# Dummy matmuls on TensorE in the picks of the middle stage and ahead of the first tile of a level

### Which function is being tuned?

```
def _moe_level(x, Wr, W1, b1, W2, b2, k):
    probs = softmax(einsum('bsd,de->bse', x, Wr))
    _, top_idx = top_k(probs, k)
    dispatch = one_hot(top_idx, E).sum(axis=-2)
    xm = x[:, :, None, :] * dispatch[..., None]
    h = relu(einsum('bsed,edf->bsef', xm, W1) + b1)
    y = einsum('bsef,efd->bsed', h, W2) + b2
    return sum(y * probs[..., None], axis=2)

x = x + gnn(layernorm(x), adj, W, b)              # x: 2048 x 256
h0 = moe_level(layernorm(x), ..., k=2)            # 4 experts, 256 -> 1024 -> 256
x = x + moe_level(h0, ..., k=2)                   # 8 experts
```

### Which lines change?

TensorE's program gets a function that multiplies zeros by an identity into a bank that nothing reads at that time (`PM`, 512 columns). It is called twelve times over in the middle stage, behind the logits that the picks start from, and nine times over ahead of a level's first tile, once all scattered rows have landed.

```
                         if new and old:
                             route_logits_pe(pe, 1, G - 1, q - 2, GB - 1)
+                            pe.wait_ge(level_scales, 2)
+                            stay_awake(12)
                     if b >= 2 and new:
                         route_t_pe(pe, q - 1, b - 1)
                         route_logits_pe(pe, 1, G, q - 2, b - 2)
...
+            def stay_awake(n):
+
+                for _ in range(n):
+                    pe.matmul(PM[:, :], ident16[:, :], zeros[:, :], start=True, stop=True)
...
                     pe.wait_ge(x1_made, NB)
                 else:
                     pe.wait_ge(xr_made, 2 * NB)
+                for b in range(GB):
+                    pe.wait_ge(rows_sent[b], 2 * 16 * NG * (l + 1))
+                stay_awake(9)
```

### What did one profiled run look like?

The page is one execution under the profiler, slowest core; times in us unless marked ns, Lnnn a source line. Parts: engine busy times, 40 slices in busy tenths (PEclk is TensorE's granted clock), DMA queues, the critical chain, the costliest instruction groups (busy, mean ns, idle before and its releaser), DMA issues. The chain is left out here.

```text
span 848.6 us, 20575 instructions
## 1 busy us (share of the span) xinstructions
PE 692.6 (82%) x5784; PEld 593.3 (70%) x5785; DVE 499.7 (59%) x1279; ACT 432.6 (51%) x724; POOL 280.3 (33%) x443
## 2 busy tenths in 40 slices
PE   5676698988249999999997675089999999999951
PEld 4555597877138888888886454068888888888840
DVE  4789737567635777775554587346774444444418
ACT  6789424333336888874442223068865444444500
POOL 5466132565721232232223046402222222222210
PEclk9899799988559999999999555579999999999985
DMA  9775054356335354532211512556522221222426
GB/s 282 230 238 208 22 172 144 82 187 174 100 95 151 104 143 143 146 102 52 52 45 38 199 54 91 162 132 151 149 51 51 50 50 50 50 50 50 137 91 233
DMA packets 106047, 99.89 MB, mean 118 GB/s; under 512 B 67009, under 2 KB 91266, under 8 KB 103746
## 3 DMA queue, kind: packets, MB, share of 16 engines
q1 hardware_dynamic: 95602, 73.62, 30.4%
q0 software_dynamic: 7968, 21.80, 7.4%
q10 hardware_dynamic: 2416, 3.70, 1.4%
HBM read 60.25 MB, written 30.47 MB: 107 GB/s over the span
## 5 line engine op out<-in xcount | busy, mean ns | idle before, releaser
L1041 ACT ACTIVATE U<-Z,tprm 128x256 f32<-128x256 f32 x352 | 178.7, 558 | 204.2 <-PE Z L1441 155.7
L1439 PE MATMUL Z<-xT,R 128*128 128x256 f16 x704 | 194.8, 277 | 44.0 <-DMA xT<-arena 42.1
L924 POOL DMA_INDIRECT ys<-yout,yid x88 | 85.8, 975 | 336.9 <-DVE yout L1206 306.7
L1231 DVE TENSOR_TENSOR rows<-U 128x512 f16<-128x512 f32 x176 | 122.1, 694 | 126.8 <-ACT U L1047 123.4
L1440 PE MATMUL Z<-xT,R 128*128 128x256 f16 x704 | 194.8, 277 | 0.0
L1441 PE MATMUL Z<-xT,R 128*128 128x256 f16 x704 | 194.7, 277 | 0.0
L1453 PE MATMUL Y<-R,U 128*128 x704 | 192.5, 273 | 2.3 <-DVE yout L1206 2.3
L1454 PE MATMUL Y<-R,U 128*128 x704 | 192.5, 273 | 0.0
L1455 PE MATMUL Y<-R,rows 128*128 x704 | 192.3, 273 | 0.0
L1439 PEld LDWEIGHTS Z<-xT,R 128*128 x704 | 70.6, 100 | 57.2 <-issue 48.0
L1366 PE MATMUL Y<-U,R 128*128 128x256 f16 x256 | 74.4, 291 | 3.8 <-DVE U L1149 3.8
(11 more groups left out here) (226 smaller groups left out, 1036.2 us busy)
## 6 DMA issues: line engine op xcount, KB each, us to landing
stage<-in_L_ffn_W_dram SPq DMA_DIRECT2D x24, 1024.0 KB
stage<-in_adj_dram SPq DMA_DIRECT2D x8, 1024.0 KB, 5.7
U<-in_adj_dram SPq DMA_DIRECT2D x8, 1024.0 KB, 5.5
R<-ys SPq DMA_DIRECT2D x16, 512.0 KB, 6.8
yout<-in_x_dram SPq DMA_DIRECT2D x18, 128.0 KB, 2.1
x_dram<-yout SPq DMA_DIRECT2D x16, 128.0 KB, 2.6
pad_rows<-zeros SPq DMA_DIRECT2D x8, 256.0 KB, 5.3
R<-x_dram SPq DMA_DIRECT2D x1, 2048.0 KB, 9.7
```

The lines of the kernel that those rows point to most:

```text
L924: pool.indirect_dma_start(ys[l], bass.IndirectOffsetOnAxis(ap=yid[:, h, i:i + 1], axis=0), yout[:, h, i, :], None).then_inc(y_sent[h], 16)
L1041: act.activation(hid[:, c, :], Z[:, c, :], ACT.Relu, bias=tprm[:, h, 2 + c:3 + c], scale=tprm[:, h, 0:1]).then_inc(hid_made, 1)
L1231: dve.tensor_tensor(hid_lo[:, h, 2 * q:2 * q + 2, :], hid[:, 2 * q:2 * q + 2, :], hid_hi[:, h, 2 * q:2 * q + 2, :], ALU.subtract).then_inc ...
L1439: pe.matmul(Z[:, c, :], hi, xT[:, h, k, :], start=(k == 0), stop=False)
```

### How long did it take before?

| what | value |
|---|---|
| median of 3 runs | 850.03 us (846.08 to 851.3) |
| the profiled execution's own time | 850.73 us |
| its span in the trace | 848.6 us |
| TensorE (PE) busy | 692.6 us, 82% |
| VectorE (DVE) busy | 499.7 us, 59% |
| ScalarE (ACT) busy | 432.6 us, 51% |
| GpSimd (POOL) busy | 280.3 us, 33% |

### What was expected?

The prediction took VectorE to pace the middle stage. Level starts at -3 us and the middle stage at +1 gave -2 us, from 850.03 to 848.0 us, range 843.0 to 853.0.

### Did it help?

New time over old: 0.997, so close to no change.

The changed kernel takes 846.39 us (median of 20 runs, 843.98 to 849.17) against 849.24 us before (20 runs, 845.74 to 851.93): ratio 0.997, 95% interval 0.9957 to 0.9983. The forecast was 848.0, from a time before of 850.03. The profiled execution took 844.55 us, with a span of 842.4 us.

What follows compares the result with a forecast made beforehand.

Steps and rivals of the forecast that it cites:

- Level 0, forecast as 2 us back of 2.9: Level 0's first tile: 27 slow matmuls cost 2.9 us in all; dummies ahead were to take 2 us back.
- the two to four microseconds forecast: First tile of a level: the clock was to rise two to four microseconds earlier with dummies ahead of it.
- Nine dummies fit in the load's time: Level starts: nine dummies, 3.8 us at the lower clock, fit the some 4.3 us before the first product, delaying nothing.
- Level 1, forecast as 1 us: Level 1's first tile: 1 us gained, with a 2.11 us wait following behind ScalarE's square of the next weights.
- a cost of 0.5 us in each of three groups: Middle stage: twelve dummies stand ahead of the next correction and place counts, costing 0.5 us a group, +1.5 us.
- 0.5 back at the last logits: End of the middle stage: the last logits were to give back 0.5 us.
- this case: Middle stage: the clock rises among the dummies, the products behind them halve and the loss nearly vanishes.
- +1 us: Middle stage in sum: +1.5 us for three groups and -0.5 for the last logits.
- That VectorE paces the stage: Middle stage: VectorE, 11.23 busy of 13.5 us, paces the group, so a faster TensorE gives little back.
- -3 and +1: Both level starts together -3 us (2 at level 0, 1 at level 1); middle stage +1 us.

### Why was the prediction right in its sum, and which of its terms were off?

The cause of the measured outcome (849.24 to 846.39 us, ratio 0.997) is the start of level 0. (Eight variants of the kernel were traced, once each.) With nine matmuls of 512 columns on zeros ("dummies") while the first tile is being loaded, its products run at the upper clock from the first one. From its first product to the transposes at its end level 0 then takes 213.9 us in all four traces that have them, against 216.0 to 216.4 us in the four that have none or only narrow ones: 2.3 us between the means, 2.4 in the change's own pair of traces, handed on unchanged through the middle stage. With dummies of 4 columns behind the same waits level 0 took 216.19 us, so it is the streaming and the clock, not the waits.

- Level 0, forecast as 2 us back of 2.9: measured 2.4 us. The mechanism was right, the size a little low. The first tile goes through 48 products in 5.4 us in place of 26. Before, the clock rose 5.5 us behind the first product; now it was up ahead of it, a larger step than the two to four microseconds forecast.
- Nine dummies fit in the load's time: right. In the trace of the change they took 3.5 and 3.6 us, less than the 3.8 forecast since the clock rose among them, and the first product still waited 0.53 and 1.40 us for the load. (From the landing of the last row to the first product of level 1 the trace of before has 4.4 us, where the forecast said 4.3.)
- Level 1, forecast as 1 us, the rest lost in a wait behind ScalarE: neither shown nor refuted in size, its reason incomplete. From the first product to the sum behind the next weights' square it took 10.3 to 11.6 us in the five traces without wide dummies ahead of it (mean 10.8), and 8.8, 10.0 and 11.0 us in the three with them (mean 9.95): 0.9 us between means whose ranges overlap. What can stop the gain is one step further back than the prediction looked: in two of those three the square waited 1.03 and 2.07 us for the load of the weights, a wait that none of the five has.
- Not foreseen at all: the lower clock can come back at TensorE's wait for that sum. Three of the six traces in which this wait stood empty show it, twice for 3.4 us and once for 6.8. From the sum to its end level 1 then takes 251.9, 251.9 and 253.1 us, in the other five traces 250.0 to 250.2, so it costs 1.8 to 3.0 us. It came with dummies ahead of level 1 (one trace of two) and without (two of four). The traced execution of before had it and that of the change did not, which makes 1.8 us of the 6.2 by which their spans differ, where the medians differ by 2.9; another 2.8 lie ahead of the sum (11.63 against 8.84 us). That the wait causes it is supported by its place, as the clock fell between 0.5 us ahead of the wait's end and 1.0 us behind it in all three; it was not settled. A rival stands: of the four traces with this wait empty and no wide dummies ahead of level 1, the two with the fall are those whose clock had risen late at the start of the level, after 27 and 24 slow products against 15 in the other two. With eight more dummies in the wait and nine ahead of each level the kernel took 842.73 us (ratio 0.996), without a second stretch; with the eight alone 845.64 us (ratio 0.9998, 0.9987 to 1.0009), no gain that the interval shows.
- Middle stage, forecast as a cost of 0.5 us in each of three groups and 0.5 back at the last logits: both terms missed. In the change's trace the stage took 68.60 us against 68.63. The dummies took 5.1 us, as forecast, but VectorE waited no longer for corrections than before (2.5 us in the stage both times), since the clock rose as they ended and the work behind them ran at nearly twice the rate. The prediction had named this case and set the loss near nothing for it, yet counted 0.5 us a group. With the middle dummies alone the clock rose later and the stage took 69.20 us, 0.57 longer, with 3.0 us of such waits. The half microsecond back did not come, as the clock had fallen again before the last logits. So +1 us was forecast and 0 to +0.6 measured. That VectorE paces the stage was right, and it is why a faster TensorE gave nothing.

The sum, -3 and +1, came out as -2 forecast against -2.9 measured. Level 0's gain, larger than forecast, and a middle stage that costs less than feared make the difference, with level 1 differing by up to 4.6 us from one trace to the next. That the time came out near the forecast is in part luck: the range of ten microseconds holds the time before as well as the time after, level 1's term was not shown, and the forecast started from 850.03 us, the median of three runs, where 20 runs gave 849.24. The spread from run to run goes in good part with the clock: of 58 other runs of the kernel before, the eight with the highest mean granted clock (0.897) have spans of 842.1 to 843.5 us and the 15 with 0.887 or less 844.7 to 850.0 us.

The Trainium skill, TensorE: Matmul & The Clock Gate, Part 1, says that "the default state is throttled, and activity releases the throttle". The traces agree: granted 0.50 on the first products of a level without wide dummies, 1.00 behind the streaming ones. It also says there that the ramp is under 1% of a typical kernel's span and that its length varies from run to run. The traces agree here too: the first products of level 1 were slow for 15 to 27 matmuls without wide dummies, and the gain of level 0 is 2.4 of 849 us, 0.3%.

### What carries over to other kernels?

In this kernel dummy matmuls paid where TensorE idled on a known wait, was next in line to bound the kernel, and nothing behind it waited for something else: there they gave back the slow start (2.4 us) at no cost that the traces show. Before counting that gain, look for what paces the stage and what the sped-up work meets next: the middle stage belonged to VectorE and gave nothing, and level 1 ran into a weight load in two traces of three. Where run times spread as much as the effect, cut the traces at fixed instructions and compare stage by stage.

### What did the runs show of the hardware that was not expected?

- Matmuls on zeros raise the clock: in all seven level starts with 512-column dummies the first product took 0.28 us, and it kept the upper clock through idle gaps of up to 1.40 us ahead of it.
- A busy TensorE is not a warm one. In the middle stage of the kernel before it was busy 10.49 of 13.5 us with small, mostly single-precision matmuls and stayed at 0.50 throughout.
- The same wait of 2.11 us ahead of the sum in level 1 was followed by a fall of the clock in two traces and by none in two others.
